# A four-bit feed-forward layer: part of its scales spread over the partitions by TensorE, and its first weights made ahead of the later masks

### What is the reference?

```python
def dequant_nvfp4(W_packed, scales, block=BLOCK_SIZE):      # BLOCK_SIZE = 32
    N = W_packed.shape[0]
    low = W_packed & 15
    high = W_packed >> 4 & 15
    idx = jnp.stack([low, high], axis=-1).reshape(N, -1)
    vals = NVFP4_LUT[idx]
    K = vals.shape[1]
    vals = vals.reshape(N, K // block, block) * scales[:, :, None]
    return vals.reshape(N, K)
...
gate_W_packed (2048, 128), gate_scales (2048, 8)
up_W_packed   (2048, 128), up_scales   (2048, 8)
down_W_packed (256, 1024), down_scales (256, 64)
```

### What does the change do?

The scales of parts 0 to 3 (2048 columns: gate and up, first halves) now stand first in DRAM, interleaved as gate, up. They are loaded as eight rows into eight partitions by one transfer, and the eight broadcast transfers carry only the other 4096 columns. GpSimd makes a selection matrix `sel` (8x128) that is one where column p belongs to row p // 16. TensorE multiplies it by the eight rows, in four matmuls of 512 columns, into PSUM banks 3, 4, 7 and 0, and VectorE takes the scales of parts 0 to 3 from there. The wait for all loads of the slot stands in `weights` of parts 4 to 7. TensorE's unread matmuls are 16 instead of 14, go to bank 1 and come behind the four new matmuls; the fourth of these waits until ScalarE has copied bank 0. VectorE makes the weights of parts 0 and 1 right after the masks of parts 2 and 3, and masks parts 4 to 7 behind them.

```diff
@@ load @@
         elif src.shape[0] == 8:
-
+            sp.dma_start(dst[0:8, 0:MLP], src[:, 0:MLP]).then_inc(k.g.scale_rows, 16)
             for a in range(8):
-                sp.dma_start(dst[16 * a:16 * a + 16, :], src[a].partition_broadcast(16)).then_inc(sem, 16)
+                sp.dma_start(dst[16 * a:16 * a + 16, MLP:], src[a, MLP:].partition_broadcast(16)).then_inc(sem, 16)
                 k.w_count[slot] += 16
@@ fp4_layer @@
+    SPREAD = (3, 4, 7, 0)
+    scale_at = (0, MLP // 2, FIRST, MLP // 2 + FIRST, MLP, MLP + PART, 2 * MLP, 2 * MLP + PART)
...
+        sel = sb("sel", [8, P])
...
+            @block.gpsimd
+            def _(pool):
+
+                nc.gpsimd.affine_select(out=sel[:], in_=k.ones[0:8, :], compare_op=ALU.is_ge, fill=0.0, base=0,
+                                        pattern=[[1, P]], channel_multiplier=-16).then_inc(s.sel_part, 1)
+                pool.wait_ge(s.sel_part, 1)
+                nc.gpsimd.affine_select(out=sel[:], in_=sel[:], compare_op=ALU.is_ge, fill=0.0, base=15,
+                                        pattern=[[-1, P]], channel_multiplier=16).then_inc(s.sel_ready, 1)
+
             @block.tensor
             def _(pe):
 
                 xT_tensor(k, pe, k.xn, 0, n, cols=True)
-                keep_busy(k, 7, 14)
-                pe.wait_ge(g.xnT_ready, k.xt + 1)
+                pe.wait_ge(g.scale_rows, 16)
+                pe.wait_ge(s.sel_ready, 1)
+                for i in range(4):
+                    if i == 3:
+                        pe.wait_ge(g.xnT_ready, k.xt + 1)
+                    nc.tensor.matmul(ps[:, SPREAD[i], :], sel[:], scales[0:8, scale_at[i]:scale_at[i] + FIRST],
+                                     start=True, stop=True).then_inc(s.sc_ready, 1)
+                keep_busy(k, 1, 16)
...
                 ln_vector(k, dve, k.x, k.xn, LN_EPS, n)
                 chain = Chain(dve, g.dve_chain, k.dve_n)
-                for i in range(2, len(parts)):
-                    bytes_of(i)
+                bytes_of(2)
+                bytes_of(3)
...
-                    if i == 0:
+                    if i < 4:
+                        dve.wait_ge(s.sc_ready, i + 1)
+                        scale = ps[:, SPREAD[i], :]
+                    else:
                         wait_weights(k, dve, slot, loaded)
+                        scale = scales[:, scale_at[i]:scale_at[i] + width]
...
-                for i in range(5):
+                weights(0)
+                weights(1)
+                for i in range(4, len(parts)):
+                    bytes_of(i)
+                for i in range(2, 5):
                     weights(i)
                 products(0, 4)
```

More of the change, by code:

```diff
@@ L105, in begin @@
                                "w_loaded0 w_loaded1 out_stored ln_chain "
-                               "raw_loaded w_exp w_scaled w_bits w_coded w_turned codes_loaded")
+                               "raw_loaded w_exp w_scaled w_bits w_coded w_turned codes_loaded scale_rows")
     free = [i for i in range(256) if nc.free_contains(i)]
@@ L1342, in sb @@
             return stack.enter_context(nc.sbuf_tensor(f"{name}_{nm}", shape, dt))
-        s = semaphores(nc, stack, name, "a_ready z_ready w_ready g_psum gelu_ready inter_ready out_psum", k.turns[slot])
+        s = semaphores(nc, stack, name, "a_ready z_ready w_ready g_psum gelu_ready inter_ready out_psum sel_part sel_ready sc_ready", k.turns[slot])
         m = sb("m", [P, PART], I32)
@@ L1437, in weights @@
                         last = nc.vector.tensor_tensor(dests[at // MLP][:, par, to:to + width], vals[:, :, par],
-                                                       scales[:, at:at + width], ALU.mult)
+                                                       scale, ALU.mult)
                     last.then_inc(s.w_ready, 1)
@@ L3434, in lay_out @@
                                         rows(L("L1_ffn_down_W_packed").T)], axis=1)
-    d["L1_ffn_scales"] = np.concatenate([L("L1_ffn_gate_scales").T, L("L1_ffn_up_scales").T,
+    halves = [L(f"L1_ffn_{w}_scales").T[:, h * MLP // 2:(h + 1) * MLP // 2] for h in range(2) for w in ("gate", "up")]
+    d["L1_ffn_scales"] = np.concatenate([*halves,
                                          L("L1_ffn_down_scales").T.reshape(8, 8, D).transpose(1, 0, 2).reshape(8, -1)],
```

### Where does the old version spend its time?

One profiled execution on the slowest core, in us unless ns is written; L12 is line 12 of the kernel. 1 busy time (PEld: TensorE's weight loads), 2 busy tenths in 40 slices (PEclk: granted clock), 3 DMA queues, 4 the chain that ended last, 5 costly groups with the idle time before them and its releaser, 6 DMA issues. The chain is left out here.

```text
span 1420.7 us, 25856 instructions
## 1 busy us (share of the span) xinstructions
PE 1231.3 (87%) x10032; PEld 848.7 (60%) x10036; DVE 1100.1 (77%) x2026; ACT 919.6 (65%) x1285; POOL 296.0 (21%) x231
## 2 busy tenths in 40 slices
PE   4999999648887998875989999987898899999887
PEld 1677777434334555554756767664586567767654
DVE  5787786396888999927588898857598888889563
ACT  3877777454666777833167777756595767677664
POOL 0000000100251111000005264350263062552400
PEclk9999999979999999987999999999899999999999
DMA  6899989102006999996069999860573799889700
GB/s 249 151 174 187 191 162 159 60 0 97 1 1 118 191 195 187 200 191 144 20 123 182 195 184 184 154 157 17 170 205 118 131 166 177 169 171 169 142 11 8
DMA packets 548298, 195.77 MB, mean 138 GB/s; under 512 B 534880, under 2 KB 535264, under 8 KB 546912
## 3 DMA queue, kind: packets, MB, share of 16 engines
q1 hardware_dynamic: 548192, 194.35, 68.4%
HBM read 59.83 MB, written 0.26 MB: 42 GB/s over the span
## 5 line engine op out<-in xcount | busy, mean ns | idle before, releaser
L687 DVE SCALAR_TENSOR_TENSOR arena<-L_xattn_sm,L_xattn_rr,arena 128x1024 f16<-128x1024 f32 x192 | 278.8, 1493 | 12.1 <-ACT arena L578 12.1
L441 PE MATMUL ps<-ctxT,L_xattn_qk 128*128 128x512 f16 x1152 | 266.3, 381 | 1.7 <-DVE L_xattn_qk L654 1.4
L563 ACT ACTIVATE L_xattn_sm<-L_xattn_sm,L_xattn_mx 128x2048 f32<-128x2048 f32 x96 | 192.3, 2003 | 81.2 <-DVE L_xattn_mx L669 80.2
L578 ACT ACTIVATE arena<-L_xattn_sm,L_xattn_rr 128x1024 f16<-128x1024 f32 x192 | 210.0, 1141 | 5.2
L453 PE MATMUL ps<-arena,ctx 128*128 128x128 f16 x2976 | 187.4, 223 | 16.9 <-DMA arena<-arena 16.7
L453 PEld LDWEIGHTS ps<-arena,ctx 128*128 128x128 f16 x2976 | 175.5, 100 | 32.9 <-DMA arena<-arena 21.6
L441 PEld LDWEIGHTS ps<-ctxT,L_xattn_qk 128*128 128x128 f16 x1152 | 111.5, 99 | 128.1 <-issue 3.7
L669 DVE CUSTOM_DVE_ANT_0 L_xattn_sm<-ps,L_xattn_bias 128x1024 f32<-128x1024 f32 x96 | 117.2, 1221 | 69.9 <-issue 69.6
L669 DVE CUSTOM_DVE_ANT_0 L_xattn_sm<-ps,L_xattn_bias,L_xattn_mx 128x1024 f32<-128x1024 f32 x96 | 123.2, 1284 | 0.8 <-DVE L_xattn_mx L669 0.5
L463 PEld LDWEIGHTS ps<-arena,ctx 128*128 128x128 f16 x1488 | 90.8, 98 | 17.1 <-DMA arena<-arena 0.2
L179 PE MATMUL ps<-ctxT,identh 128*128 128x512 f16 x346 | 91.6, 400 | 7.7 <-PEq L353 3.0
(11 more groups left out here) (539 smaller groups left out, 2109.0 us busy)
## 6 DMA issues: line engine op xcount, KB each, us to landing
L_ffn_ring<-in_L_ffn_experts SPq DMA_DIRECT2D x34, 384.0 KB, 3.6
arena<-in_L_xattn_w SPq DMA_DIRECT2D x36, 320.0 KB, 3.9
arena<-in_L_ffn_experts SPq DMA_DIRECT2D x8, 768.0 KB, 7.8
arena<-in_L_xattn_w SPq DMA_DIRECT2D x6, 640.0 KB, 14.0
arena<-arena SPq DMA_TRANSPOSE x193, 4.5
arena<-in_L_ffn_codes SPq DMA_DIRECT2D x1, 3072.0 KB, 10.9
arena<-in_L_ffn_scales SPq DMA_DIRECT2D x8, 384.0 KB, 22.7
arena<-in_L_attn_w SPq DMA_DIRECT2D x1, 2163.0 KB, 8.7
```

The lines of the kernel that those rows point to most:

```text
L441: last = nc.tensor.matmul(ps[:, at, :], qk[:, h // 2, qp, h % 2, b * P:(b + 1) * P], k.ctxT[:, cp, b, at * 512:(at + 1) * 512], start=(a = ...
L563: nc.scalar.activation(sm[:, u % 2, :], sm[:, u % 2, :], ACT.Exp, bias=mx[:, u % 2, 1:2], scale=-1.0, accum_out=rs[:, u % 2:u % 2 + 1]).th ...
L578: nc.scalar.mul(pp[:, u % 2, 0, at], sm[:, u % 2, at], rr[:, u % 2:u % 2 + 1]).then_inc(s.p_high, 1)
L687: nc.vector.scalar_tensor_tensor(pp[:, u % 2, 1, at], sm[:, u % 2, at], rr[:, u % 2:u % 2 + 1], pp[:, u % 2, 0, at], ALU.mult, ALU.subtrac ...
```

### What were the times without the change?

| | us |
|---|---|
| median of 3 runs | 1428.22 |
| lowest, highest of the 3 | 1422.49, 1431.65 |
| the profiled execution, its device time | 1422.41 |
| the profiled execution, its span | 1420.7 |

### What did the forecast say?

It took VectorE's 8.08 us wait for scales, ahead of `w_ready` 6, to bound the block. Less 0.9 us of new wait, the gain is 7.2 us: 1428.2 - 7.2 = 1421.0 us, range 1414 to 1428.

### What happened to the run time?

Change in run time: -0.46%.

The changed kernel takes 1420.22 us (median of 20 runs, 1414.51 to 1428.46); the kernel before 1428.21 us (median of 20, 1421.04 to 1431.65). The ratio is 0.9954, with a 95% interval from 0.9938 to 0.9970. The medians differ by 8.0 us, the ratio alone stands for 6.6 us (4.3 to 8.9). The forecast was 1421.0 us, 7.2 us less.

A forecast was written before the change was run, and what follows sets the result against it.

The forecast's parts named there:

- What bounds the block: L1_ffn block: VectorE's moment of `w_ready` 6, after 8.08 us idle for scales, then 27.9 us of TensorE's work.
- the smaller transfers: Scale broadcasts with two thirds of the bytes: last landing about 649, worth 0 because the wait is hidden either way.
- The new wait of VectorE: At the multiplies of part 0, VectorE waits 0.9 us, until 647.0, for TensorE's first eight-row matmul.
- The selections on GpSimd: Two selections at the block's start, 2 x 0.29 us, done before 642: free, with 3 us to spare.
- Part 5 ready: VectorE finishes part 5's weights (`w_ready` 6) at 670.6 instead of 677.74, a gain of 7.2 us.
- TensorE's start: Group 0 starts about 654.5 at the full clock; group 7 ends at 668.3, before group 8 can start at 670.6.
- the signs of being wrong: Part 0 multiplied after 650, VectorE's DMA wait at part 4, group 7 ending after `w_ready` 6, clock 0.50 behind 670.
- rival B: At TensorE's start the clock stays at half until 657, group 8 starts 1.0 late: gain 6.1, time 1422.1; chance 0.15.
- the likeliest case: The forecast itself: 7 to 8 us gained in the block, chance 0.5.
- Rival A: Clock falls in TensorE's gap before group 8, losing 1.7 us: gain 5.5, time 1422.7; chance 0.27.
- Rival C: The eight scale rows land late, TensorE waits at 645; if done last, block 2.0 us longer, 1430.2; chance 0.03.
- Multiplies from PSUM: Eight VectorE multiplies with one PSUM source cost 0 extra (bounds 0 to 0.1 us); by the skill's rule 0.5 us.

The follow-up runs named there:

- more_bytes: Changed kernel plus eight extra broadcast transfers of 1664 columns into unused columns, 94% of the old bytes: block 58.6 us (changed kernel 59.1), ratio 0.9950.
- early_spread: Changed kernel without unread matmuls, selection made in the program's first block, three of four eight-row matmuls ahead of the transposes: block 58.5 us, ratio 0.9936.
- old_order: Changed kernel with VectorE's order of before (all masks first), eight-row and unread matmuls kept: block 58.9 us, ratio 0.9929.
- unread_8rows: Changed kernel with its 16 unread matmuls reading eight rows instead of 128: block 62.4 us, ratio 0.9976.
- order_only: Kernel before with only VectorE's order changed, all scales still by broadcast transfer: block 69.3 us (64.9 before), ratio 1.0021.
- no_unread: Changed kernel without its 16 unread matmuls: block 58.2 us, ratio 0.9958.
- late_masks: Changed kernel, VectorE's old order, no unread matmuls, first-block selection, three eight-row matmuls before transposes, masks and spreading of parts 6, 7 after part 5's weights: block 55.6 us, ratio 0.9908.

### Why was the prediction right, and where it was not?

- *What bounds the block.* Right: the wait for the scales stood in front of everything, and the block shrank when it went. more_bytes showed that the smaller transfers have no part in it, as the prediction said, and the transfers landed at +7.9 where it had 649, which is +8.2.
- *The new wait of VectorE.* 0.9 us was predicted, 1.22 measured. The price of the matmuls was right (7.19 us for four, where 1.71 each gives 6.85 and the last one's end). The wait was longer by 0.13 us between the transposes and the first new matmul, by 0.13 from this one's start to the multiplies (2.18 where the prediction has 2.05), and by 0.1 that VectorE saved on its way there. The selections on GpSimd, called free, made the first masks 0.2 us longer; that put off both engines and is not in the wait. With it, the multiplies began at +6.7 instead of +6.2. early_spread and old_order each took the wait away.
- *Part 5 ready.* Predicted 670.6 - 640.8 = +29.8, measured +30.4: the same 0.5 us of the multiplies, and products of 1.45 us instead of 1.34.
- *TensorE's start.* This step failed. "The clock rose between 650 and 651 after TensorE had been busy since 644; if it does so again" gave a start at 654.5 (+13.7) and a slack of 2.3 us. It started at +17.4, and group 7 ended 0.9 us after part 5 was ready, which the prediction lists among the signs of being wrong. unread_8rows showed the reason: matmuls over eight rows did not bring the clock back, so its rise came only under the unread ones of 128 rows, at +16.4. The prediction had this as rival B with 0.15, at a gain of 6.1 us; 5.8 were measured in the block. So the likeliest case did not come, and the rival did.
- *Rival A, the fall of the clock in the gap.* It did not happen in the changed kernel, as the late start left no gap. It happened in order_only and early_spread, at the predicted price of 1.7 us, and not in no_unread with the same 2.06 us of idle time.
- *Rival C, late rows.* TensorE's first eight-row matmul started right behind the transposes, so the rows were there. In early_spread the first one started with the block, at 642.86, so there they had landed by +0.0. The exact moment no trace shows.
- *ScalarE.* Its spreading was to end near 655 (+14.2) and ended at 660.95 (+15.5); nothing waited for it.
- *Multiplies from PSUM.* Taken as 0, and the eight have a median of 684 ns beside 691 of the earlier trace rows. The 0.5 us that would follow from the Trainium skill, "VectorE: DVE Perf Modes", section "The TRN2 errata", are not there.
- *The time.* 1420.22 beside 1421.0. This agreement is partly luck: the block gained 5.8 and not 7.2 us, and the medians of 20 runs differ by 8.0, more than the block can account for; the interval of the ratio (4.3 to 8.9 us) holds all three.

### What carries over to other kernels?

When a stall goes, work out for each engine when it could be ready, and compare the two latest, since here the second lay 0.9 us behind the first and took that much of the gain. Moving work ahead helps only if its inputs are there: here the reorder brought VectorE to scales that were not. Matmuls over a few rows are no substitute for full ones when a clock has to come back (only 8 and 128 rows were tried), and unread work should not stand in front of real work that could do the same: here real groups at half the clock were 0.9 us better than unread ones. An engine that starts much too early is not always safe either, if it then stands idle just in front of the stretch that sets the end: the clock fell there in two of three such gaps of 2.06 us.

### What did the runs show of the hardware?

- **Rows count for the clock.** Sixteen float16 matmuls over eight rows, behind four float32 ones over eight rows, left the granted clock at 0.50 for all of their 14 us (645.2 to 659.2). With 128 rows in those sixteen it rose at about +16 in each of four profiles; with eight it rose at +23. In early_spread and late_masks the clock fell while TensorE was busy with eight-row matmuls. Between 8 and 128 rows nothing was tried. In time a matmul over eight rows costs as much as over 128: the eight records of the four float32 ones took 7.19 us, so they started about 0.85 us apart, which is the price worked out from the 128-row rows. The Trainium skill, "TensorE: Matmul & The Clock Gate", section "Part 2: What happens when you issue a matmul", says that the time goes by the columns streamed, and the trace agrees.
- **GpSimd and VectorE.** Two selections of 0.28 and 0.36 us on GpSimd over eight partitions made VectorE's two masks beside them take 0.97 us together instead of 0.76. The masks took 0.97 us in all seven profiles with the selections in this block, and 0.76 in the six without. The Trainium skill, "SBUF — State Buffer", section "SBUF: two separate sides", says that the two engines share a pair of ports, which one of them holds for a whole instruction; this agrees with the 0.2 us, but which instruction waited for which was not tried.
- **The same idle time, two outcomes.** 2.06 us of idle TensorE left the clock at 1.00 in no_unread and brought it to 0.50 in order_only and early_spread. What else decides was not varied, and stays open.
